# A macaron transformer layer on eight cores: the first two norms turned by TensorE, W1's block sums made behind the first matmul

### What is the reference?

```python
def _quantize(W):
    gamma = jnp.mean(jnp.abs(W))
    return jnp.clip(jnp.round(W / (gamma + EPS)), -1.0, 1.0)
def ffn(x, W1, b1, W2, b2):                      # d_ff = 4096, D = 1024
    h = relu(einsum('bsd,fd->bsf', x, _quantize(W1)) + b1)
    return einsum('bsf,df->bsd', h, _quantize(W2)) + b2
def attention(x, w_q, w_k, w_v): ...             # one head of 1024, causal softmax
x = L0_attn_x                                    # (16, 2048, 1024) float32
x = x + 0.5 * ffn(layernorm(x), W1, b1, W2, b2)
x = x + attention(layernorm(x), w_q, w_k, w_v)
x = x + 0.5 * ffn(layernorm(x), W1, b1, W2, b2)
```

### What was edited?

LN1 and LN2 of chunk 0 no longer go through DRAM: TensorE transposes the tiles into PSUM against an identity, and VectorE copies them out. W1's quantized blocks are stored as they are to a new tensor `w1b`; GpSimd makes the block sums only once the first matmul is through, reloading five of the eight slices from `w1b`. W2's loads are assigned to other slots, and W2's block sums are made in a buffer of their own (`tb2`), which is free once `product_a` is through. Waits move with this: FA of chunk 1 waits for two of the four W2 sums instead of all four stores, and the stores are waited for during its third slice.

```diff
-SLOT = [13, 14, 15, 12] + list(range(12))
-W1_SLOT = {j: j // 4 * 3 + j % 4 - 1 for j in range(16) if j % 4}
+FREED = [11] + list(range(11))
+SLOT = [13, 14, 15, 12] + FREED
+W1_SLOT = {j: FREED[j // 4 * 3 + j % 4 - 1] for j in range(16) if j % 4}
...
# SyncE
-                    e.dma_start(out=w1q[fs, :, 0:2048], in_=W1S_(fs % 3, 0)).then_inc(dS1[fs % 3], 16)
-                    e.dma_start(out=w1q[fs, :, 6144:7168], in_=W1S_(fs % 3, 1)[:, 1024:2048]
-                                ).then_inc(dS1[fs % 3], 16)
+                    e.dma_start(out=w1b[fs], in_=W1_(fs % 3)).then_inc(dS1[fs % 3], 16)
...
-            e.wait_ge(s_q, 32)
+            e.wait_ge(s_q, 16 + 5)
             for i in range(UT):
                 load_x(1, i)
+            e.wait_ge(s_q, 32)
...
+        def first_entries():
+            e.wait_ge(dTB, 64)
+            for n in range(3):
+                load_entry(n)
...
         def first_loads():
             e.wait_ge(dB, 96)
-            e.wait_ge(dTB, 64)
+            e.wait_ge(g_t, 4)
             for g in range(4):
                 load_w1(1, g)
-            for n in range(3):
-                load_entry(n)
...
+                if n == 4 and name == "P7":
+                    first_entries()
...
# load_w1: the last piece comes in two DMAs
+                e.dma_start(out=to[:, 5120:6144], in_=w1q[fs, :, 3072:4096]).then_inc(sem, 16)
+                e.dma_start(out=to[:, 6144:7168], in_=w1b[fs, :, 3072:4096]).then_inc(sem, 16)
...
# TensorE
+        def flipped(which, i, ps, idm):
+            n = LN[which, 0] + i
+            src = [(xm, ym), (xm_h, ym_h)][which == "LN1"][n % 2]
+            e.wait_ge(v_xm, n + 1)
+            for ci in range(DC):
+                m = e.transpose(ps[:, ci * 128:(ci + 1) * 128], src[:, ci * 128:(ci + 1) * 128], idm)
+            return m
+        def first_rows():
+            e.wait_ge(v_id, 1)
+            for i in range(UT):
+                b, u = open_bank(R, freeT)
+                state["rows"].append((b, u))
+                flipped("LN1", i, pTh[b], id_h).then_inc(fullT[b], 1)
+        def first_keys(i):
+            b, u = open_bank(A, freeA)
+            state["keys"].append((b, u))
+            flipped("LN2", i, pAb[b], id_sb[:]).then_inc(fullA[b], 1)
...
# in FA 0's second product, behind each tile; the last one inside product_a
+                    if fc == FC - 1 and i > 0:
+                        first_keys(i - 1)
...
+                if n == 5:
+                    first_keys(UT - 1)
...
# VectorE: the copies out of PSUM (first_rows likewise)
+        def first_keys(i):
+            b, u = A.take()
+            keys = big_bf[:, K0:K0 + DC * T].rearrange("p (c t) -> p c t", c=DC)
+            e.wait_ge(fullA[b], u)
+            e.tensor_copy(keys[:, :, i * 128:(i + 1) * 128], pAb[b][:, :].rearrange("p (c t) -> p c t", c=DC)
+                          ).then_inc(freeA[b], 1)
...
# ScalarE: quantize of W1
-                    e.wait_ge(dS1[fs % 3], 32 * (fs // 3))
-                    e.wait_ge(g_w1, 4 * (fs - 2))
+                    e.wait_ge(dS1[fs % 3], 16 * (fs // 3))
...
# GpSimd: the block sums now stand behind the bias and the casting loads
+        order = [5, 6, 7, 0, 1, 2, 3, 4]
+        slots = [fs % 3 for fs in order[:3]]
+        def reload(k):
+            fs, s = order[k], slots[k % 3]
+            e.wait_ge(dS1[fs % 3], 16 * (fs // 3 + 1))
+            e.dma_start(out=W1_(s), in_=w1b[fs]).then_inc(dRL[s], 16)
+        loads = [0, 0, 0]
+        e.wait_ge(fullA[3], FC // 4)
+        for k, fs in enumerate(order):
+            w = slots[k % 3]
+            if k >= 3:
+                loads[w] += 1
+                e.wait_ge(dRL[w], 16 * loads[w])
+            if k >= 2:
+                e.wait_ge(dTS[k % 2], 16 * (k // 2))
...                                    # the four sums of a slice, as before
+            e.dma_start(out=w1q[fs], in_=tb[:, k % 2]).then_inc(dTS[k % 2], 16)
+            if k + 3 < FS:
+                reload(k + 3)
         e.wait_ge(s_q, 32)
+        e.wait_ge(fullA[3], 14)
```

More of the change, by code:

```diff
@@ L91 @@
 PIECE_END = {"P1": 0, "P2": 1, "P7": 2, "P3": 3}
-PIECE_AT = (0, 1, 2, 5, 7)
 W1_AT = {"P1": 0, "P2": 1, "P6": 2, "P5": 3, "P7": 4, "P3": 5, "P4": 6}
@@ L165, in build_program @@
     out = nc.dram_tensor("out", [NSEQ * T, D], F32, kind="ExternalOutput").ap()
-    w1q = nc.dram_tensor("w1q", [FS, 128, 7 * 1024], FP8, kind="Internal").ap()
+    w1b = nc.dram_tensor("w1b", [FS, 128, 4096], FP8, kind="Internal").ap()
+    w1q = nc.dram_tensor("w1q", [FS, 128, 4096], FP8, kind="Internal").ap()
     lnx = nc.dram_tensor("lnx", [3 * NU, 16, 32, 4, 256], F16, kind="Internal").ap()
@@ L218, in W1S_, with W1_ @@
         return rg[:, o:o + 2048]
+    def W1_(s):
+        return rg[:, 8192 + s * 4096:8192 + (s + 1) * 4096]
     def W1P_(parity):
@@ L244, in WV_ @@
         return big_bf[:, o + ci * 512:o + (ci + 1) * 512]
+    tb2 = big_f8[:, 3 * 8192:4 * 8192].rearrange("p (a d) -> p a d", a=2)
     def W2B_(j, k, piece):
@@ L267, in build_program @@
     part = s3.bitcast(F32).reshape([128, 4, 2, 256])
+    id_h = part.bitcast(F16).reshape([128, 4096])[:, 0:128]
     P1_PART, P7_PART = part[:, 0], part[:, 1]
@@ L332, in build_program @@
     pTb = [t.bitcast(BF16) for t in pT]
+    pTh = [t.bitcast(F16) for t in pT]
+    pAb = [t.bitcast(BF16) for t in pA]
     def SEM(name):
@@ L351, in build_program @@
     dWr = SEM("dWr")
-    dWr0 = SEM("dWr_pool")
-    dT0 = SEM("dT_pool")
+    v_id = SEM("v_id")
+    dRL = [SEM(f"dRL{i}") for i in range(3)]
     v_tr = SEM("v_tr")
@@ L424, in pass_of, with tile_of @@
         return [k for k in ORDER if k[0] != "AT"].index((kind, c)) - 1
[L427 to L432, removed]
+    def tile_of(which, c, i):
+        return LN[which, c] - 2 * UT + i
     def wait_turned(e, which, c):
         u = LN[which, c] // 4
[L437 to L463, removed]
+        e.wait_ge(dT[u % 2], 64 * (u // 2))
     def sync_prog(e):
@@ L472, in ln_write @@
         def ln_write(which, c, i):
-            ln_write_on(e, which, c, i)
-        def ln_read(which, c):
-            ln_read_on(e, which, c)
+            n = tile_of(which, c, i)
+            src, dst = (ym, lnk) if which == "LN2" else (ym_h, lnx)
+            e.wait_ge(v_tr, n + 1)
+            e.dma_start(out=dst[n // 4, (n % 4) * 4:(n % 4 + 1) * 4].rearrange("a j q e -> (a j) (q e)"),
+                        in_=src[:, :]).then_inc(dWr, 16)
+        def ln_read(which, c):
+            n = tile_of(which, c, 0)
+            if which == "LN2":
+                src = lnk[n // 4]
+                dst = xa_bf
+            else:
+                src = lnx[n // 4]
+                dst = XT[which == "LN3"]
+            e.wait_ge(dWr, 16 * (n + UT))
+            for q in range(4):
+                e.dma_start(out=dst[32 * q:32 * q + 32, 0:4096].rearrange("j (a e) -> j a e", a=16),
+                            in_=src[:, :, q, :].rearrange("a j e -> j a e")).then_inc(dT[n // 4 % 2], 16)
         def load_w2(k, s):
@@ L515, in start @@
             for i in range(3):
-                e.wait_ge(dS1[i], 32 * len([f for f in range(FS) if f % 3 == i]))
+                e.wait_ge(dS1[i], 16 * len([f for f in range(FS) if f % 3 == i]))
             for g in range(4):
@@ L532, in load_w1 @@
         def load_w1(n, g):
-            lo, hi = PIECE_AT[g] * 1024, PIECE_AT[g + 1] * 1024
-            e.dma_start(out=W1P_(n % 2)[:, lo:hi], in_=w1q[n % FS, :, lo:hi]).then_inc(dW1[n % 2][g], 16)
+            fs, to, sem = n % FS, W1P_(n % 2), dW1[n % 2][g]
+            if g < 2:
+                e.dma_start(out=to[:, g * 1024:(g + 1) * 1024], in_=w1b[fs, :, g * 1024:(g + 1) * 1024]
+                            ).then_inc(sem, 16)
+            elif g == 2:
+                e.dma_start(out=to[:, 2048:5120], in_=w1q[fs, :, 0:3072]).then_inc(sem, 16)
+            else:
+                e.dma_start(out=to[:, 5120:6144], in_=w1q[fs, :, 3072:4096]).then_inc(sem, 16)
[4 more added lines that the diff above has]
+                load_entry(n)
         def hooks(kind, c):
@@ L626, in sync_prog @@
                 if kind == "FA" and c == 0:
-                    A.skip(16)
+                    A.skip(20)
         for i in range(8):
@@ L633, in tensor_prog @@
         A, Y, R = Ring(4), Ring(2), Ring(2)
-        state = {"ff2": 0}
+        state = {"ff2": 0, "keys": [], "rows": []}
         def open_bank(ring, free):
@@ L674, in ffn1_direct @@
         def ffn1_direct():
-            transposed("LN1", 0)
+            for b, u in state["rows"]:
+                e.wait_ge(freeT[b], u)
             x8 = xa.rearrange("p (b c i) -> p b c i", c=DC, i=32)
@@ L700, in product1 @@
             g = [k for k in range(4) if name in PIECES[k]][0]
-            e.wait_ge(dW1[n % 2][g], 16 * (n // 2 + 1))
+            e.wait_ge(dW1[n % 2][g], (32 if g == 3 else 16) * (n // 2 + 1))
             if u > 1:
@@ L867, in outputs @@
                             m.then_inc(full[b], 1)
```

(85 more changed lines are left out.)

### Where does the old version spend its time?

How to read it: one execution, slowest core, us unless ns; L and a number is a source line. 1 busy time by engine, 2 the same in 40 slices (tenths; PEclk the granted TensorE clock), 3 DMA queues, 4 the chain that set the end, 5 groups by cost and what they waited for, 6 DMA issues and landing times.

```text
span 2316.3 us, 39356 instructions; the slowest of 8 cores (2306.2 to 2316.3 us)
## 1 busy us (share of the span) xinstructions
PE 2105.3 (91%) x13236; PEld 1280.9 (55%) x13236; DVE 1330.2 (57%) x2056; ACT 653.1 (28%) x1481; POOL 309.5 (13%) x136
## 2 busy tenths in 40 slices
PE   0369579999999999999999998999999999999979
PEld 0124237564758447664576647474667447574464
DVE  1497476474756467464474657474765457473543
ACT  4465124131414024121232214040424024130240
POOL 0497541001100011000010011000200011000100
PEclk9999799999999999999999999999999999999989
DMA  9776745565555725554365655556455644564142
GB/s 310 221 251 116 192 163 155 181 182 177 143 172 165 213 85 160 177 168 153 83 166 170 175 177 149 167 164 200 138 173 172 182 139 135 175 168 143 51 119 110
DMA packets 169167, 378.63 MB, mean 163 GB/s; under 512 B 15312, under 2 KB 94288, under 8 KB 148432
## 3 DMA queue, kind: packets, MB, share of 16 engines
q1 hardware_dynamic: 162528, 355.00, 51.4%
q0 software_dynamic: 2896, 16.78, 3.0%
q10 hardware_dynamic: 3552, 4.34, 0.7%
HBM read 325.73 MB, written 58.72 MB: 166 GB/s over the span
## 4 chain that ended last, share of the span: by engine, by line
PE 76%; DMA 11%; DVE 6%; issue 4%; ACT 2%; SPq 1%; DVEq 0%; ACTq 0%; POOL 0%; POOLq 0%
PE pA L785 22%; PE pA L707 19%; PE pY L785 9%; PE pY L707 8%; PE pA L816 4%; PE pY L832 3%; PE pA L684 2%; DMA lnx<-ym 2%; PE pA L864 2%; ACT s L1300 2%; PE pY L864 2%; DMA big<-w1t 1%; DMA xa<-lnx 1%; DMA lnk<-ym 1%; PE pA L802 1%
## 5 line engine op out<-in xcount | busy, mean ns | idle before, releaser
L785 PE MATMUL pA<-big,hb 128*128 128x512 fp8e4 x2400 | 525.6, 379 | 1.2 <-DVE big L1085 1.2
L1300 ACT ACTIVATE s<-pA,b_sb 128x256 f32<-128x256 f32 x720 | 302.0, 471 | 706.1 <-PE pA L707 701.5
L785 PEld LDWEIGHTS pA<-big,hb 128*128 128x128 bf16 x2400 | 234.7, 98 | 278.3 <-issue 2.1
L1032 DVE TENSOR_TENSOR hb<-pY,s 128x512 bf16<-128x512 f32 x240 | 164.7, 686 | 176.6 <-ACT s L1300 75.8
L707 PE MATMUL pA<-rg 128*128 128x256 f16 x1920 | 236.5, 273 | 10.8 <-ACT s L1300 10.7
L707 PEld LDWEIGHTS pA<-rg 128*128 128x128 fp8e4 x1920 | 185.4, 98 | 45.7 <-issue 20.4
L1415 POOL TENSOR_TENSOR big<-big,b2h 128x1024 f32<-128x1024 f32 x32 | 75.1, 2347 | 957.2 <-DVE xm L933 957.2
L707 PE MATMUL pA<-big,rg 128*128 128x256 f16 x1536 | 181.0, 274 | 18.8 <-DMA big<-lnx 16.0
L1415 POOL TENSOR_TENSOR x<-x,b2h 128x1024 f32<-128x1024 f32 x32 | 78.7, 2462 | 794.3 <-DVE xm L933 794.1
L707 PE MATMUL pA<-xa,rg 128*128 128x256 f16 x1344 | 161.8, 277 | 16.0 <-DMA xa<-lnx 9.9
L707 PEld LDWEIGHTS pA<-big,rg 128*128 128x128 fp8e4 x1536 | 150.2, 98 | 41.0 <-issue 21.5
(11 more groups left out here) (116 smaller groups left out, 2433.0 us busy)
## 6 DMA issues: line engine op xcount, KB each, us to landing
big<-w2s SPq DMA_DIRECT2D x105, 1024.0 KB, 5.4
rg<-w1q SPq DMA_DIRECT2D x120, 384.0 KB, 3.4
rg<-w1q SPq DMA_DIRECT2D x240, 128.0 KB, 3.1
rg<-w1q SPq DMA_DIRECT2D x120, 256.0 KB, 2.8
big<-w2t SPq DMA_DIRECT2D x16, 1024.0 KB, 7.6
lnx<-ym SPq DMA_DIRECT2D x60, 256.0 KB, 2.1
big<-wv_d SPq DMA_DIRECT2D x14, 1024.0 KB, 5.8
big<-w1t SPq DMA_DIRECT2D x12, 1024.0 KB, 27.7
```

Source lines behind the costliest of these rows:

```text
L785: m = e.matmul(ps[b][:], lhs[:, fc, :], W2S_(n % 3, fc), start=(fc == 0 and name in OPENS), stop=(fc == 15), skip_group_check=True)
L1032: e.tensor_tensor(h, ps[b][:].rearrange("p (s t) -> p s t", s=2), extra, ALU.add).then_inc(free[b], 1)
L1300: m = e.activation(dst[:, s], pA[b][:, s * 256:(s + 1) * 256], func, bias=b1_sb[:, fc:fc + 1])
```

### How long did it take before?

| what | value |
|---|---|
| median of 3 runs | 2319.05 us (2315.6 to 2330.55) |
| profiled execution | 2318.09 us, span of the slowest core 2316.3 us |
| TensorE (PE) busy | 2105.3 us, 91% of the span |
| 420 to 1000 us: PE busy | 572.47 of 580 us |
| scale of W1 known (L979 starts) | 69.82 us |
| first FFN matmul (L684) / first of its second product (L754) | 94.31 / 174.24 us |
| first matmul of attention 0 (L802) / of FA of chunk 1 (L707) | 286.64 / 337.74 us |
| one W1 block-sum step of GpSimd (L1428 to L1428) | 157.83 to 167.31 us, that is 9.48 us |
| casting loads on GpSimd's queue: L1442 issued | 194.57 us |
| wv_d<-wv, two DMAs, median time to landing | 41.0 us |
| DMA share from 211 to 263 us | 1.00 |

### What happened to the run time?

About level: a run takes 0.43% more time than it did.

The changed kernel takes 2327.6 us (median of 20 runs; 2322.37 for the kernel before, run beside it). The ratio is 1.0043, with a 95% interval of 1.0028 to 1.0058: 0.4% slower, within 1%, where 2288 us were forecast. The profiled execution has a span of 2323.6 us, before 2316.3.

A forecast was written before the change was run, and what follows sets the result against it. TensorE bounds the kernel after about 340 us, its work unchanged; the opening gets some 58 us ahead, of which 28 to 32 stay after GpSimd's chain of moved block sums, giving 2288 us, range 2266 to 2302.

The forecast's parts named there:

- The way to attention: Opening, on TensorE: first matmul near 72 us, not 94; FFN1's second near 140, not 174.2; attention near 228, not 286.6.
- GpSimd's sums had paced the first product: First stage, 95 to 174 us: GpSimd busy 70.4 us with block sums, TensorE 61.2; stage to take 65 to 68, not 80.
- The way in which the lead is lost: After the first stage: block sums move onto a GpSimd chain that gates what follows, so not all of 58 us survives.
- 28 to 32 of 58 us would stay: Some 58 us ahead at attention; 28 to 32 us left after GpSimd's chain and SyncE's wait hold the next FFN.
- The first store of W1's sums back near 200 us: GpSimd's chain: sums start near 162, casting loads take 41 us; first store back near 200, then the third step runs.
- six steps: GpSimd's chain of W1's block sums, after the first store's return: six steps at 9.6 us, ending near 258.
- the fourth store of W2's sums: End of GpSimd's chain: two of W2's sums done near 295, all four stored near 341; SyncE waits for the fourth.
- About 7 us from the fourth store to the sixth of the eight slices of that FFN: Next FFN: SyncE's wait for the store near 341 holds W1's loads; sixth slice starts near 348, where it started at 376.
- The rival that the prediction gave the other side: GpSimd's six steps each wait about 8 us for reloads: stores end near 389, sixth slice near 394; 2337 us, no own chance.

### Why was the prediction wrong?

**The main cause.** Turning the first two norms on TensorE is worth about 32 us: with the norms so turned and both kinds of block sums back where they were, the kernel took 2286.57 us (four runs) against 2318.96 for the kernel before, ratio 0.986. Moving W1's and W2's block sums behind the first matmul and behind the product of the query and key weights then costs about 1.8% (1.0043 / 0.986 = 1.0186), some 42 us, and turns the gain into a loss of 0.4%. With W1's sums alone put back the ratio was 0.9951, so each of the two moves costs about half of that. The moved sums form one chain on GpSimd, and the end of the opening hangs on it: with two casting loads (float32 weights loaded as bf16) taken from ahead of its first store, the chain came 22 us earlier, TensorE reached the second product of the first FFN of chunk 1 21.7 us earlier (380.62 us instead of 402.34), and the time fell by 0.89%.

**The way to attention was right.** The prediction said that the first matmul would start near 72 us, the second product near 140 and attention near 228. They started at 72.42, 143.44 and 228.10. That GpSimd's sums had paced the first product was right as well: with W1's sums put back there, the second product started at 153.34.

**The way in which the lead is lost was right in the main, its size was not.** The prediction said that the sums would gate what follows, and that 28 to 32 of 58 us would stay. None stayed: the second product of chunk 1's first FFN started 7.0 us later than before (4.8 in the mean of the eight cores). Two terms of its sum were too small.

- *The first store of W1's sums back near 200 us.* It was taken from 41 us for the casting loads to land. The sums began at 167.92, not near 162, and the store was issued at 176.81; the third step could start only at 224.92, after an idle time of 36.78 us. The last of the casting loads took 54.2 us from issue to landing. From there on the chain ran as foreseen: six steps of 9.7 us to 283.26 (58 us, predicted 58), and the fourth store of W2's sums let SyncE go on at 367.90, predicted near 341. So this one term carried 25 to 27 us through to the end.
- *About 7 us from the fourth store to the sixth of the eight slices of that FFN.* SyncE first issues three loads of 1 MB and only then W1's. In the run with gaps between GpSimd's operations, in which nothing else held that slice, it started 14.6 us after SyncE came free (375.53 to 390.17). That is 7 to 8 us more.

Together these are some 34 us; what the forecast had left as gain was 28 to 32. The path into attention 0 was not named either: SyncE's stores of the next norm stand behind its wait for all of W1's sums, so VectorE waited 33.3 us and TensorE 35.15 us there.

**What was missed altogether, and hidden by the second gate.** Two things hold the first FFN of chunk 1: W1's loads behind SyncE's wait for the fourth store, which the prediction had, and VectorE, which it had not. That FFN now runs beside W2's sums and the bias additions, and VectorE's bf16 maximum was shut out for up to 11.96 us; the kernel before had these sums done by then, and its longest maximum was 1.87 us. This block, not W1's loads, is what TensorE's fifth slice waited for in the changed kernel (12.89 us). Alone it is not the cause of the loss: with gaps between GpSimd's operations the longest maximum fell to 1.95 us, and the ratio stayed at 1.005, since TensorE then waited 28.60 us for W1 instead. Some 8 us of that wait come from the gaps themselves, which made GpSimd's chain longer (the fourth store was issued at 370.87 instead of 362.36). By the 14.6 us above, an estimate, the changed kernel's sixth slice would have started near 382.5 without the block; it started near 384 (383.24 plus the 0.87 us of the block of matmuls ahead of it). With the gaps, and SyncE's wait for the stores moved to the seventh slice as well, that FFN's first product took 76.5 us instead of 87.3 in the mean of the cores, and the time was 0.74% less than that of the changed kernel; some 6 of these 17 us lie behind the opening, and their cause is not shown.

**The rival that the prediction gave the other side** was that each of six steps would wait 8 us for its reload, for 2337 us. (Its sum has 5 us from the fourth store to the sixth slice, where the forecast has 7.) No step waited for a reload; the later steps follow one another at 9.5 to 10.2 us. The direction came from one long wait ahead of them.

The Trainium skill, page "SBUF — State Buffer", section "Who interferes with whom", says that a VectorE instruction in a two-port mode and a GpSimd instruction share a pair of ports, and that whichever issues second "fully blocks". The trace agrees that the maximum is held beside GpSimd (bf16 to bf16 in SBUF: 0.29 us by itself, 11.96 us there), and that the addition ahead of it, which reads PSUM, is not (0.69 us at most). Which of the two issued first the trace does not show: the maximum is recorded from 362.68, the first bias addition from 362.96, and GpSimd was issuing a DMA from 362.36. The traces show one thing more: the block spanned five GpSimd instructions that followed one another, and not one.

The Trainium skill, page "DMA: Bandwidth & Descriptors", section "Two DMAs through the same engine are not ordered", says that within one queue of one DMA engine descriptors start in order. The store of 512 KB that took 48.0 us to land behind the casting loads, and 3.6 us in the median of the eight, agrees with it; but five stores of that size, issued on SyncE's queue at the same time (from 176.41, against 176.81), took as long (median 47.7 us), so that the order alone is not shown to be the reason:

```profile
DMA to landing us min/median/max: 2.9/3.6/48.0
...
w1q<-s POOLq DMA_DIRECT2D x8, 512.0 KB, 3.6
w2s<-big SPq DMA_DIRECT2D x5, 512.0 KB, 47.7
```

### What carries over to other kernels?

Work that is moved out of a stage that it paces has to be followed to its last reader: here a chain that starts 76 us later (167.92 against 91.61), behind transfers in the same queue, gates SyncE, and SyncE's fixed order spreads the wait to norm stores and weight loads that have nothing to do with the sums. A transfer's time to landing in one place of the schedule is no price for another, when what is in flight beside it changes. Where a stage has two waits that end within a few microseconds of each other, taking one away can show nothing; open both before calling either harmless, and look whether the edit that opens one moves the other.

### What did the runs show of the hardware that was not expected?

- A VectorE maximum on bf16 in SBUF was held over several GpSimd instructions that followed without a gap (11.96 us across five of 2.3 us; 11.97 and 9.67 us in two of the other runs), while waits of GpSimd for its own last result, which leave a small gap, cut the longest to 1.95 us (2.80 in the other run with gaps).
- A plain store of 512 KB, issued behind five casting loads that write 6 MB on the same queue, landed after 48.0 us. With two of the five issued some 30 us earlier, where the DMA engines were about a third busy in the changed kernel (share 0.32 from 145 to 163 us), the step that waits for it started at 202.69 instead of 224.92 us.
- In 36 us of attention 0 in which TensorE was nearly idle (261 to 297 us, 0.85 us busy) the granted clock was 0.54 of the full 2.4 GHz, close to the lower level of 1.2 GHz, and the first groups of eight matmuls in the first FFN of chunk 1 after its later waits took 1.86 us, against 1.04 us once it had run on.
